# RWKV block on eight cores: the recurrence's stages start in the mix stage, run one pair ahead, and GpSimd takes the last low parts

## The chip, the cores and the metric

One Trainium2 chip, 8 cores, float32 data. The metric is the device time of one call in microseconds, that of the slowest core. All 8 cores run the same program on different 1024 tokens of the input; nothing is exchanged between them.

## The reference, cut to what matters

```python
B, T, C, H = 4, 2048, 512, 2048
xn = layernorm(x)
# attention part
shifted = pad(xn, one token)[:, :-1]
xr, xk, xv = mu_q * xn + (1 - mu_q) * shifted          # q in r, k, v
r, k, v = xr @ Wr.T, xk @ Wk.T, xv @ Wv.T
def step((aa, bb, pp), (kt, vt)):                      # scan over the tokens, per channel
    ww = u + kt;  p = max(pp, ww);  e1 = exp(pp - p);  e2 = exp(ww - p)
    y = (e1 * aa + e2 * vt) / (e1 * bb + e2)
    ww2 = -exp(w) + pp;  p2 = max(ww2, kt);  e1b = exp(ww2 - p2);  e2b = exp(kt - p2)
    return (e1b * aa + e2b * vt, e1b * bb + e2b, p2), y
att = (sigmoid(r) * y) @ Wo.T
# feed-forward part
hidden = fwht(silu(xn @ W1.T) * (xn @ W3.T))           # Walsh-Hadamard over 2048
out = x + att + hidden @ W2.T
```

## The kernel before, in words

Everything is in channel-major tiles of 128 partitions x 512 tokens. Each product is made three times (`three`, lines 628 to 630: high x high, high x low, low x high), because both operands are split into a rounded high part, made by ScalarE, and the rest, the low part, made by a subtraction on VectorE or GpSimd. The program is written by hand for each engine, each in its own fixed order; semaphores join them. It has three stages on TensorE.

- **Mix stage.** 40 units (`mix_unit`), ten rounds of four: K and V for the four groups of 512 tokens, R for the last two groups. A unit is 12 matmuls. The input of unit n is made in three steps: `mix_first(n)` (ScalarE, line 749), `mix_whole(n)` (VectorE, 1053), then `mix_high(n)` (ScalarE, 769) and `mix_low(n)` (VectorE, 1059). The engines' loops do these four units ahead of TensorE. After a round of four units ScalarE copies its four banks to `kvr` (`evacuate`, 778). There are three pairs of banks for this and each round uses two: round 7 (units 28 to 31, K of the last group) has banks 6, 7, 2, 3, and round 8 (units 32 to 35) has 4, 5, 6, 7. So the second half of unit 32 waits until `evacuate(7)` has read bank 6. `W2_AT` puts eight chunks of the folded W2 (8 matmuls each) between units.
- **Up stage.** 8 pairs p of hidden rows; each pair is 7 products ("pieces", in the order 1, 2, 6, 5, 7, 3, 4), each for two halves i, 84 matmuls in all (a Strassen-like scheme). ScalarE copies banks (`copy`), makes Silu (`gate_a`, `gate_b`) and the weights' high parts (`weight_hi`), GpSimd makes sums of weights and low parts (`weight_sums`, `weight_lo`), VectorE adds and multiplies.
- **Down stage.** 20 steps i (16 of W2, 4 of Wo), 24 matmuls each. Step i needs `hs[i % 3]`, whose high halves are made by ScalarE (`hidden_hi`, 893) and low halves by VectorE (`hidden_low`, 1217) or GpSimd (573); and `w_down`.

The recurrence (`wkv(w, stage)`, on VectorE) runs for 8 blocks w of 128 channels x 512 tokens (w 0 to 3 in the first half of the tokens, 4 to 7 = `_A` to `_D` in the second), in stages 0 to 6: 0 the maximum scan (1131, 1132), 1 the exponents (1137 to 1139), 2 and 3 the scans of sums (1145 to 1153), 4 numerator and denominator (1157, 1160), 5 the reciprocal (1163, 1164), 6 the result (1168, 1172). Between stages 1 and 2 ScalarE makes four ACTIVATEs (`exponents`, 844 and 845, and twice `exponentials`, 851). `WKV_UP[p]` and `WKV_DOWN[i]` say which (w, stage) stands in which pair or step; `EXP_DOWN` where ScalarE does its part in the down stage. In ScalarE's order of pair p the exponentials stand ahead of `gate_b(p)` and of `copy(p + 1, 1, ...)`.

## Time and profile before

| what | value |
|---|---|
| median of 3 runs | 441.47 us (441.25 to 442.15) |
| profiled execution's own time | 441.6 us |
| its span (slowest core, core 3) | 439.7 us |
| spans of the cores | 434.9 to 439.7 us |
| TensorE busy | 408.5 us, 93% |
| VectorE, ScalarE, GpSimd busy | 359.1, 269.0, 290.9 us |

The span is from a core's first to its last instruction; 1.9 us of the time lie around it. Core 3 has the longest span, core 5 the second, 439.2 us. Rows are of core 3 where nothing else is said.

### The profile page before, as it was taken

The numbers are of one execution on the slowest core, as the hardware profiler recorded it, in microseconds if no ns is written. First come the engines' busy times: TensorE is split into PE (matmuls) and PEld (weight loads), VectorE is DVE, ScalarE is ACT, GpSimd is POOL, SyncE is SP. The second block draws the span as 40 slices with busy tenths as digits, with TensorE's granted clock in tenths as the row PEclk, the third lists the DMA queues.
The fourth block names the chain that finished last, engine by engine and source line by source line (L and its number), as shares of the span: only waits on it lengthen the run. The fifth ranks groups of instructions, "written<-read, shape, count | busy, mean of one in ns | idle before, by whom it ended". The sixth has DMA issues, their size and how long they took to land.

```text
span 439.7 us, 5391 instructions; the slowest of 8 cores (434.9 to 439.7 us)
## 1 busy us (share of the span) xinstructions
PE 408.5 (93%) x1760; PEld 329.5 (75%) x1760; DVE 359.1 (82%) x425; ACT 269.0 (61%) x441; POOL 290.9 (66%) x226
## 2 busy tenths in 40 slices
PE   0598999999999999799999999999999999899997
PEld 0476878867886887678888888887788887677785
DVE  3654757869988799396998999899898999999914
ACT  3589786787858766854785496477537627342310
POOL 1436953865659999799979989998313736294210
PEclk9899999999999999969999999999999999899999
DMA  7773084037431040415140532417769434321005
GB/s 198 252 184 94 3 191 97 6 91 170 119 95 34 16 113 31 147 45 188 32 163 21 174 95 98 158 47 194 246 220 306 154 112 143 123 72 45 1 0 191
DMA packets 38890, 51.33 MB, mean 117 GB/s; under 512 B 19024, under 2 KB 19280, under 8 KB 38864
## 3 DMA queue, kind: packets, MB, share of 16 engines
q1 hardware_dynamic: 38288, 50.87, 39.4%
q10 hardware_dynamic: 576, 0.14, 0.2%
q8 instruction: 14, 0.23, 0.2%
q14 instruction: 12, 0.10, 0.1%
HBM read 36.32 MB, written 14.68 MB: 116 GB/s over the span
## 4 chain that ended last, share of the span: by engine, by line
PE 50%; POOL 23%; ACT 12%; issue 6%; DVE 4%; DMA 4%; SPq 1%; ACTq 0%; POOLq 0%; DVEq 0%
PE banks L628 16%; PE banks L630 15%; PE banks L629 15%; POOL w_unit L530 6%; POOL w_sums L543 3%; POOL w_sums L546 3%; POOL w_sums L548 3%; POOL w_sums L544 3%; DMA rows<-x_rows 3%; ACT rows L756 2%; POOL w_far L530 1%; POOL w_c L568 1%; DVE res L1319 1%; ACT banks L749 1%; ACT e L851 1%
## 5 line engine op out<-in xcount | busy, mean ns | idle before, releaser
L530 POOL TENSOR_TENSOR w_down<-raw,w_down 128x512 fp32r<-128x512 f32 x20 | 32.1, 1604 | 63.5 <-ACT w_down L811 63.5
L628 PE MATMUL banks<-mix,w_kvr 128*128 128x512 f32 x160 | 64.2, 401 | 6.0 <-DVE mix L1059 3.4
L628 PE MATMUL banks<-w_down,hs 128*128 128x512 f32 x160 | 64.0, 400 | 3.2 <-issue 3.1
L630 PE MATMUL banks<-w_down,hs 128*128 128x512 f32 x160 | 63.3, 396 | 0.0
L629 PE MATMUL banks<-mix,w_kvr 128*128 128x512 f32 x160 | 63.1, 394 | 0.0
L629 PE MATMUL banks<-w_down,hs 128*128 128x512 f32 x160 | 63.0, 394 | 0.0
L630 PE MATMUL banks<-mix,w_kvr 128*128 128x512 f32 x160 | 63.0, 394 | 0.0
L530 POOL TENSOR_TENSOR w_unit<-w_sums,w_unit 128x512 fp32r<-128x512 f32 x32 | 49.6, 1577 | 7.9 <-ACT w_unit L811 7.9
L1059 DVE TENSOR_TENSOR mix<-banks,mix 128x512 fp32r<-128x512 f32 x40 | 27.4, 686 | 25.8 <-ACT mix L769 25.6
L628 PE MATMUL banks<-x_sums,w_unit 128*128 128x512 f32 x96 | 38.7, 403 | 2.9 <-ACT one L870 2.9
L628 PEld LDWEIGHTS banks<-mix,w_kvr 128*128 128x128 f32 x160 | 30.4, 190 | 14.2 <-issue 3.8
L628 PEld LDWEIGHTS banks<-w_down,hs 128*128 128x128 f32 x160 | 30.4, 190 | 11.9 <-issue 5.6
L629 PE MATMUL banks<-x_sums,w_unit 128*128 128x512 f32 x96 | 38.5, 401 | 0.0
L630 PE MATMUL banks<-x_sums,w_unit 128*128 128x512 f32 x96 | 38.3, 399 | 0.0
L628 PE MATMUL banks<-x_straight,w_unit 128*128 128x512 f32 x96 | 37.4, 390 | 0.8 <-ACT five L870 0.8
L769 ACT ACTIVATE mix<-banks 128x512 fp32r<-128x512 f32 x40 | 24.2, 606 | 22.1 <-DVE banks L1053 14.2
L629 PE MATMUL banks<-x_straight,w_unit 128*128 128x512 f32 x96 | 37.4, 389 | 0.0
L630 PE MATMUL banks<-x_straight,w_unit 128*128 128x512 f32 x96 | 37.4, 389 | 0.0
L630 PEld LDWEIGHTS banks<-w_down,hs 128*128 128x128 f32 x160 | 30.4, 190 | 7.0
L555 POOL TENSOR_TENSOR w_parts<-w_a,w_parts 128x1024 fp32r<-128x1024 f32 x8 | 20.0, 2497 | 23.6 <-ACT w_parts L818 21.9
L630 PEld LDWEIGHTS banks<-mix,w_kvr 128*128 128x128 f32 x160 | 30.5, 190 | 6.7
L629 PEld LDWEIGHTS banks<-w_down,hs 128*128 128x128 f32 x160 | 30.5, 191 | 6.6
(132 smaller groups left out, 1066.2 us busy)
## 6 DMA issues: line engine op xcount, KB each, us to landing
raw<-units_w SPq DMA_DIRECT2D x32, 256.0 KB, 3.3
hid<-hidden_late SPq DMA_DIRECT2D x16, 512.0 KB, 5.2
w_a<-w_chunks SPq DMA_DIRECT2D x8, 512.0 KB, 4.7
w_turned<-w_c SPq DMA_DIRECT2D x8, 512.0 KB, 5.7
hidden_late<-one SPq DMA_DIRECT2D x16, 256.0 KB, 3.6
hidden_late<-hid_b SPq DMA_DIRECT2D x16, 256.0 KB, 3.4
raw<-w_turned SPq DMA_DIRECT2D x16, 256.0 KB, 3.7
raw<-units SPq DMA_DIRECT2D x12, 256.0 KB, 4.9
```

Of the source, the lines that this page charges most:

```text
L530: pool.tensor_tensor(to[:, 1, :], split_source(name), to[:, 0, :].bitcast(f32), ALU.subtract)\
L543: pool.tensor_tensor(to[:, 1, :], w3[:, near], w3[:, far], ALU.add).then_inc(sums_made, 1)
L544: pool.tensor_tensor(to[:, 2, :], w1[:, near], w3[:, near], ALU.subtract).then_inc(sums_made, 1)
L546: pool.tensor_tensor(to[:, 0, :], to[:, 1, :], w1[:, near], ALU.subtract).then_inc(sums_made, 1)
L548: pool.tensor_tensor(to[:, 3, :], w1[:, far], to[:, 0, :], ALU.subtract).then_inc(sums_made, 1)
L555: pool.tensor_tensor(*chunk_split(c), ALU.subtract).then_inc(w2_lo, 1)
L628: pe.matmul(to, a_hi, b_hi, start=first, stop=False, skip_group_check=True)
L629: pe.matmul(to, a_hi, b_lo, start=False, stop=False, skip_group_check=True)
L630: return pe.matmul(to, a_lo, b_hi, start=False, stop=last, skip_group_check=True)
L756: act.activation(a, a, ACT.Identity, bias=shift[:, g, t:t + 1], scale=rstd[:, g, t:t + 1])\
L769: act.activation(mix[:, n % AHEAD, 0, :], bank[n % MIX_F], ACT.Copy).then_inc(mix_hi, 1)
L1059: dve.tensor_tensor(m[:, 1, :], bank[n % MIX_F], m[:, 0, :].bitcast(f32), ALU.subtract)\
```

## The change

Four things are changed.

1. Blocks of the recurrence are moved forward. `WKV_MIX` puts stages 0 to 3 of block 0 into VectorE's loop of the mix stage, behind units 27, 28, 32 and 34, and `EXP_MIX` its four ACTIVATEs into ScalarE's loop at n = 30, which is just ahead of `evacuate(7)`. In the up stage each pair now does what the next pair did.
2. The down stage has blocks 5 to 7 and stages 2 to 6 of block 4, a stage pair at a time, over steps 2 to 16.
3. The low parts in the four Wo steps (16 to 19), of both halves, go from VectorE to GpSimd, all but the last one.
4. The load of the Hadamard matrix goes from ScalarE's queue to SyncE's, behind four loads of weights.

```diff
-WKV_UP = [([(w, 0)], [(w, 1), (w - 1, 5)], [(w - 1, 6)]) if p % 2 == 0 else ([(w, 2)], [(w, 3), (w, 4)], [])
-          for p in range(PAIRS) for w in [p // 2]]
-WKV_UP[0] = ([(0, 0)], [(0, 1)], [])
+WKV_MIX = {27: (0, 0), 28: (0, 1), 32: (0, 2), 34: (0, 3)}
+EXP_MIX = 30
+WKV_UP = [([(w, 0)], [(w, 1), (w - 1, 5)], [(w - 1, 6)]) if p % 2 else ([(w, 2)], [(w, 3), (w, 4)], [])
+          for p in range(PAIRS) for w in [(p + 1) // 2]]
+WKV_UP[0] = ([], [(0, 4)], [])
...
-            5: [(_A, 2), (_A, 3)], 6: [(_A, 4), (_A, 5)], 7: [(_A, 6), (_C, 0), (_C, 1)],
+            6: [(_C, 0), (_C, 1)], 7: [(_B, 2), (_B, 3)], 8: [(_B, 4)], 9: [(_B, 5), (_B, 6)],
...
-EXP_DOWN = {4: _A, 5: _B, 8: _C, 11: _D}
-
-GPSIMD_DOWN = range(4, 16)
+EXP_DOWN = {2: _A, 4: _B, 7: _C, 11: _D}
+
+GPSIMD_DOWN = [(i, h) for i in range(4, ND) for h in range(HALVES) if (h or i >= FT) and (i, h) != (ND - 1, 1)]
...
             load_raw(3)
+            sp.dma_start(had[:, :], hadamard).then_inc(had_loaded, 16)
...
-            act.dma_start(had[:, :], hadamard).then_inc(had_loaded, 16)
...
                 if n in (28, 30, 32):
                     input_hi(n // 2 - 14)
+                if n == EXP_MIX:
+                    exponents(0)
+                    exponentials(0, 0)
+                    exponentials(0, 1)
...
-                        if stage == 1:
+                        if stage == 1 and w < UP_W:
                             exponents(w)
...
             hidden_hi(2, 0)
             hidden_hi(2, 1)
+            exponents(EXP_DOWN[2])
+            exponentials(EXP_DOWN[2], 0)
+            exponentials(EXP_DOWN[2], 1)
...
                     fold(W2_AT.index(n + 1))
+                if n in WKV_MIX:
+                    wkv(*WKV_MIX[n])
```

On ScalarE, around the end of round 7 (the `kvr<-banks` copies), the order before was this, from the high part of unit 34 on:

```order
L769 ACTIVATE mix<-banks 128x512
L749 ACTIVATE banks<-xt_own,one_less_mu 128x512
L838 ACTIVATE x_straight<-xt_own 128x1024
L778 ACTIVATE kvr<-banks 128x512 x4
L769 ACTIVATE mix<-banks 128x512
```

and now it is this:

```order
L773 ACTIVATE mix<-banks 128x512
L753 ACTIVATE banks<-xt_own,one_less_mu 128x512
L842 ACTIVATE x_straight<-xt_own 128x1024
L848 ACTIVATE e<-z 128x1024
L849 ACTIVATE e<-z 128x1024
L855 ACTIVATE e<-e 128x1024 x2
L782 ACTIVATE kvr<-banks 128x512 x4
L773 ACTIVATE mix<-banks 128x512
```

Four ACTIVATEs of 1024 columns now stand between the high part of unit 34 and the copies of round 7.

On VectorE, from the last of unit 32's steps on (`mix_whole(32)`, loop n = 27), the changed kernel has this; the two rows of `pab`, the two of `z` and the copy to `state` are new, the rest stood there before in the same order:

```order
L1063 SCALAR_TENSOR_TENSOR banks<-xt_own,vec,banks 128x512
L1141 COPY pab<-state 128x1
L1142 SCALAR_TENSOR_TENSOR pab<-decay,state,kvr 128x512
L1069 TENSOR_TENSOR mix<-banks,mix 128x512
L1063 SCALAR_TENSOR_TENSOR banks<-xt_own,vec,banks 128x512
L1055 TENSOR_TENSOR w_b<-banks,w_a 128x8x64
L1056 TENSOR_TENSOR w_b<-banks,w_a 128x8x64
L1147 SCALAR_TENSOR_TENSOR z<-pab,decay,kvr 128x512
L1148 SCALAR_TENSOR_TENSOR z<-kvr,vec,pab 128x512
L1149 COPY state<-pab 128x1
L1069 TENSOR_TENSOR mix<-banks,mix 128x512
```

So the low parts of units 32 and 33 and the whole of unit 34 come behind five more instructions.

On VectorE in the down stage, before, between the low parts (`hs`) of steps 9 and 10 (rows 281 to 286 of its program):

```order
L1217 TENSOR_TENSOR hs<-hid,hs 128x512
L1157 TENSOR_TENSOR z<-e,pab 128x1024
L1160 TENSOR_TENSOR z<-z,e 128x1024
L1163 RECIPROCAL z<-z 128x512
L1164 COPY state<-pab 128x2
L1217 TENSOR_TENSOR hs<-hid,hs 128x512
```

and now, between the low parts of a step with stage 4, of the next, with stages 5 and 6, and of the one behind it:

```order
L1227 TENSOR_TENSOR hs<-hid,hs 128x512
L1167 TENSOR_TENSOR z<-e,pab 128x1024
L1170 TENSOR_TENSOR z<-z,e 128x1024
L1227 TENSOR_TENSOR hs<-hid,hs 128x512
L1173 RECIPROCAL z<-z 128x512
L1174 COPY state<-pab 128x2
L1178 SCALAR_TENSOR_TENSOR z<-z 128x512
L1182 SCALAR_TENSOR_TENSOR kvr<-kvr,z 128x512
L1227 TENSOR_TENSOR hs<-hid,hs 128x512
```

Stage 4 and the reciprocal no longer lie between the same two low parts.

## Rows read from the trace of the kernel before

A row of a stretch gives its bounds and length in us, then the busy us and the number of instructions of PE, PEld, DVE, ACT and POOL, the granted clock, the DMA engines' share and GB/s. A row of a timeline gives start and length in us, engine, line and instruction, and in brackets the idle time before it and what ended that.

**Rows 1.** The page's busy line of each engine; then stretches of core 3.
```profile
PE 408.5 (93%) x1760; PEld 329.5 (75%) x1760; DVE 359.1 (82%) x425; ACT 269.0 (61%) x441; POOL 290.9 (66%) x226
180.00:190.00 10.00, 7.13 (x27) 5.54 (x26) 4.73 (x5) 8.78 (x12) 7.51 (x7) 0.83 0.61 206
190.00:200.00 10.00, 10.00 (x38) 8.06 (x38) 8.63 (x9) 5.11 (x10) 9.84 (x9) 0.82 0.00 0
```
**Rows 2.** TensorE's first instructions behind its gaps, from the timeline.
```profile
135.74 0.50 PE L628 MATMUL banks<-mix,w_kvr 128*128 128x512 f32 x1 [0.62 <-ACT kvr L778]
137.77 0.49 PE L669 MATMUL banks<-w_parts,had_r 128*128 128x512 f32 x1 [0.37 <-POOL w_parts L555]
173.42 0.47 PE L628 MATMUL banks<-x_straight,w_unit 128*128 128x512 f32 x1 [0.80 <-ACT five L870]
187.45 0.77 PE L628 MATMUL banks<-x_sums,w_unit 128*128 128x512 f32 x1 [2.87 <-ACT one L870]
317.09 0.47 PE L628 MATMUL banks<-x_sums,w_far 128*128 128x512 f32 x1 [0.58 <-DVE three L1190]
377.22 0.47 PE L628 MATMUL banks<-w_down,hs 128*128 128x512 f32 x1 [1.79 <-issue]
```
**Rows 3.** ScalarE around the copies of round 7.
```profile
133.04 0.60 ACT L769 ACTIVATE mix<-banks 128x512 fp32r<-128x512 f32 x1 [0.25 <-DVE banks L1053]
135.11 2.05 ACT L778 ACTIVATE kvr<-banks 128x512 f32<-128x512 f32 x4
```
**Rows 4.** VectorE from unit 32's low part to unit 34's whole.
```profile
128.73 0.69 DVE L1059 TENSOR_TENSOR mix<-banks,mix 128x512 fp32r<-128x512 f32 x1 [0.67 <-ACT mix L769]
129.80 0.75 DVE L1053 SCALAR_TENSOR_TENSOR banks<-xt_own,vec,banks 128x512 f32<-128x512 f32 x1 [0.38 <-ACT banks L749]
132.26 0.75 DVE L1053 SCALAR_TENSOR_TENSOR banks<-xt_own,vec,banks 128x512 f32<-128x512 f32 x1
```
**Rows 5.** VectorE: the maximum scan and the exponents, contended and not.
```profile
282.54 6.95 DVE L1132 TENSOR_TENSOR_SCAN pab<-decay,state,kvr 128x512 f32<-128x512 f32 x1
330.23 1.28 DVE L1132 TENSOR_TENSOR_SCAN pab<-decay,state,kvr 128x512 f32<-128x512 f32 x1
331.55 0.75 DVE L1137 SCALAR_TENSOR_TENSOR z<-pab,decay,kvr 128x512 f32<-128x512 f32 x1
332.21 1.79 DVE L1138 SCALAR_TENSOR_TENSOR z<-kvr,vec,pab 128x512 f32<-128x512 f32 x1
```
**Rows 6.** GpSimd where that scan would now stand.
```profile
131.83 1.31 POOL L567 TENSOR_TENSOR w_a<-w_b 128x512 f32<-128x512 f32 x1 [5.05 <-DVE w_b L1046]
```
**Rows 7.** ScalarE in pair 0 of the up stage.
```profile
181.31 2.01 ACT L851 ACTIVATE e<-e 128x1024 f32<-128x1024 f32 x2
183.34 1.28 ACT L880 ACT_TABLE_LOAD   x1
186.73 1.06 ACT L870 ACTIVATE one<-banks 128x512 f32<-128x512 f32 x2
```
**Rows 8.** GpSimd: pair 1's first low parts.
```profile
177.39 2.57 POOL L530 TENSOR_TENSOR w_unit<-raw,w_unit 128x512 fp32r<-128x512 f32 x2
```
**Rows 9.** VectorE ahead of step 10 of the down stage.
```profile
370.65 2.21 DVE L1160 TENSOR_TENSOR z<-z,e 128x1024 f32<-128x1024 f32 x1
372.90 3.35 DVE L1163 RECIPROCAL z<-z 128x512 f32<-128x512 f32 x1
376.44 0.68 DVE L1217 TENSOR_TENSOR hs<-hid,hs 128x512 fp32r<-128x512 f32 x1
```
**Rows 10.** The two parts of the down stage, as stretches.
```profile
319.90:369.40 49.50, 49.50 (x217) 40.38 (x215) 46.64 (x51) 27.73 (x41) 20.55 (x13) 1.00 0.59 191
369.40:436.40 67.00, 63.76 (x265) 50.27 (x264) 53.88 (x54) 18.79 (x31) 26.14 (x17) 0.97 0.21 69
```
**Rows 11.** ScalarE and VectorE at the start.
```profile
22.91 0.30 ACT L917 ACTIVATE had_r<-had 128x128 fp32r<-128x128 f32 x1
14.71 0.69 DVE L1020 BATCH_NORM_STATS2 stats<-rows 128x6 f32<-128x512 f32 x1 [4.31 <-DMA rows<-x_rows]
```

More of the change, by code:

```diff
@@ L329, in wait_hidden_lo @@
         def wait_hidden_lo(eng, i):
-            gpsimd = len([j for j in GPSIMD_DOWN if j <= i])
+            gpsimd = len([j for j, _ in GPSIMD_DOWN if j <= i])
             eng.wait_ge(hid_lo, HALVES * (i + 1) - gpsimd)
@@ L620, in _ @@
                 weight_lo(DOWN[i])
-                if i in GPSIMD_DOWN:
-                    hidden_low(i, 1)
+                for h in range(HALVES):
+                    if (i, h) in GPSIMD_DOWN:
+                        hidden_low(i, h)
         @block.tensor
@@ L1310, in _ @@
             for i in range(2, ND):
-                hidden_low(i, 0)
-                if i not in GPSIMD_DOWN:
-                    hidden_low(i, 1)
+                for h in range(HALVES):
+                    if (i, h) not in GPSIMD_DOWN:
+                        hidden_low(i, h)
                 for w, stage in WKV_DOWN.get(i, ()):
```

7 lines of the change are left out of this document (3 added, 4 removed).

## The prediction

> **What bounds the kernel now.** I read first the busy line and TensorE's stretches [rows 1]: TensorE is busy 93% of the span, no other engine over 82%, so a change counts only where it takes away or adds a gap of TensorE. A matmul of 128x512 takes 49.5 / 217 = 0.228 us from start to start in a stretch without a gap (first row of [rows 10]). Then the timeline of TensorE's gaps [rows 2]. There is one in the mix stage that ScalarE ends (0.62 us, unit 32 waits for the copy of round 7), one that GpSimd ends (0.37), then in pair 0 of the up stage 0.80 us, in pair 1 2.87 us, in the last pair 0.58, and in the down stage 1.79 us at step 10 and several smaller ones. The gap of 2.87 us costs more than itself: between 180 and 200 us the granted clock is 0.83 and 0.82 [rows 1], so part of it is at the lower of the two levels, 1.2 instead of 2.4 GHz, behind an engine that stood idle. 27 + 38 = 65 matmuls fit into 20 us where 20 / 0.228 = 88 would have; less one for the instructions that straddle a bound counted twice, 24 x 0.228 = 5.5 us are lost, 2.87 by waiting and 2.6 by the clock. I take both together as the price of such a gap on this core.
>
> **The mix stage: a loss.** Two queues are made longer there, and TensorE waits for the second.
>
> First VectorE [rows 4]. Before, unit 34's whole (1053, 132.26 us) let ScalarE make its high part at 133.04 [rows 3]. Now stages 0 and 1 stand ahead of it. Stage 0 is the scan; it takes 1.28 us or 6.95 us [rows 5]. The long one ran while GpSimd was at work. Which one comes here is told by GpSimd: before 131.83 us it had waited 5.05 us for the fold of a chunk [rows 6], and the fold comes behind stage 0, so at 128 to 129.3 us GpSimd is idle. I take 1.28 us. VectorE's idle 0.67 and 0.38 us there [rows 4] take up most of it: 0.2 us of delay is left. Stage 1 is 0.75 us and 0.75 to 1.79 us [rows 5] and a small copy, and falls when GpSimd has begun: 1.5 to 2.5 us. Together unit 34's whole is 1.7 to 2.7 us later; I take 1.9, nearer to the lower end, since GpSimd is at work beside the second of the two only.
>
> The Trainium skill ("SBUF — State Buffer", section "Who interferes with whom") says that a VectorE instruction with two SBUF inputs and a GpSimd instruction that reads SBUF exclude one another, and that the first to issue keeps the port for the whole instruction. By that rule even a contended scan waits for one GpSimd instruction only, 1.28 + 1.31 = 2.6 us, and the loss here could grow by 1.3 us at most. The trace does not agree, with its 6.95 us, so I keep 5.7 us more as the bound.
>
> Then ScalarE. `exponents(0)` and `exponentials(0, ...)` are four ACTIVATEs of 1024 columns; a pair of them takes 2.01 us [rows 7], so 3.9 us with their overlap. They stand directly ahead of the copies of round 7, which began at 135.11 us [rows 3]. These begin now at 135.11 + 1.9 + 3.9 = 140.9 us. Queued behind them are the four copies and the high parts of units 35 and on. TensorE waits for the first copy with the second half of unit 32: it went on at 135.74, 0.63 us behind the copies' start, and goes on now at about 141.5. That is 5.8 us more; the GpSimd gap of 0.37 behind it [rows 2] vanishes, so 5.4 us. Bounds: 5.2 (VectorE's 1.7) to 6.2 (2.7), with a contended scan 11.
>
> The gap is then about 6.4 us long. The trace of before has no such gap in the middle of the program; the nearest cost 2.6 us in clock on core 3, and less on core 5 (below). I take 2.0 us, bounds 0.9 and 3.4 (the latter if the lower clock holds for twice 3.4 us of work).
>
> What is late next: stages 2 and 3 (behind units 32 and 34) are two scans of at least 1.28 us and two products of about 0.7, 4 to 6 us on a VectorE that now also waits for ScalarE. TensorE's stall hides most of that, since the mixes run four units ahead; but the high part of unit 38 and the copies of round 8 come late, and unit 36's second half needs these. I take 0.6 us, bounds 0 (VectorE free of GpSimd) and 1.8.
>
> **The start of the up stage: the gain of that.** In pair 0 ScalarE has the four ACTIVATEs and two table loads, to Exp and back to Silu (1.28 us each), ahead of `gate_b` and of the copy `one<-banks` at 186.73 us, for which TensorE waited until 187.45 [rows 2, 7]. All of it goes: 4 + 2.6 = 6.5 us of ScalarE, more than the gap. The gap of 2.87 us and its clock go, 5.5 us on core 3. The 0.80 us of pair 0 I do not count: VectorE's scan ahead of the sum goes, but pair 1's first low part from GpSimd was ready only at about 178.7 us (half of the row that starts at 177.39 [rows 8]), and TensorE began pair 1 at about 173.42 + 24 x 0.228 = 178.9 (the last two pieces of pair 0 behind its gap [rows 2]). The wait would move there. Bounds 0 and 0.8, I take 0.1.
>
> In pairs 1 to 6 the same pieces stand one pair earlier, with the same neighbours. Value 0, hidden by TensorE, which had only the small gaps there; if GpSimd is no longer ahead after pair 0, up to 1 us.
>
> **The last pair.** Now (4, 0), (4, 1), (3, 5), (3, 6) stand in pair 7, in place of (3, 2), (3, 3), (3, 4). The reciprocal of 3.35 us [rows 9] takes the place of stage 4, and stage 6 comes newly ahead of `add_gate_b`, whose product frees a bank of step 0. The gap of 0.58 us [rows 2] stays; I add 0.6 us, bounds 0 and 1.5.
>
> **The down stage: a gain.** TensorE waits for step 10 at 377.22, and VectorE makes that step's low part at 376.44, behind stage 4, the reciprocal (372.90, 3.35 us) and a copy [rows 9]. A step of 24 matmuls is 24 x 0.228 = 5.5 us, and stage 4 (two instructions of 2.2 us) with stage 5 is 4.4 + 3.35 + 0.3 = 8.1 us, more than a step. The change splits these, so that the fullest step has the low part, the reciprocal, its copy and two products of about 0.7: 0.7 + 3.6 + 1.4 = 5.7 us, and the others less; and it takes four stages of blocks 3 and 4 out of the stage. The stage lasts 116.5 us [rows 10] for 480 matmuls, which make 109.4: 7.1 us are lost, all of it behind step 8. I take 5.6 of them as gained; 1.5 stay with the first matmul of each step and the end. Bounds 3.5 (GpSimd's share holds some) and 6.6. I take the same for the other cores. The low parts of the Wo steps on GpSimd cost nothing: it is busy 26.14 of the last 67 us [rows 10]. Without that cover each would be 1.3 us [rows 6] on a step.
>
> **The load of the matrix.** It is needed at 22.91 us, and VectorE waits 4.31 us for the rows of group 1 until 14.71 us [rows 11]. Ahead of these lie 2.5 MB of loads; the matrix's 64 KB are 2.5% of that, 0.4 us of 14.7. It leaves that traffic: a gain of 0.2, bounds 0 and 0.4.
>
> **The sum.** Loss: 5.4 + 2.0 + 0.6 + 0.6 = 8.6 us. Gain on core 3: 5.5 + 0.1 + 5.6 + 0.2 = 11.4, net 2.8. Core 5 has the second longest span, 439.2 us. I bound its gain in pair 1 from below by the wait alone, 2.9, and from above by 5.5, and take 3.8: 9.7 in all, net 1.1. Then core 5 is the slowest, 439.2 - 1.1 = 438.1 us of span, with the 1.9 us around it 440.0. The profiled execution had 441.6, the median is 441.47, 0.13 less, which is inside what I can tell. Forecast: 440.0 us. A measurement of this kernel can tell about 0.2% (0.9 us) from no change.
>
> **Rivals.**
> - *No stall at unit 32* (0.11). If ScalarE's four ACTIVATEs found an idle place, the loss would be 0.6 and the gain 9.7 to 11.4: 431 to 432 us. For it speaks that ScalarE is only 61% busy; against it, that the place is fixed in its order, directly ahead of the copies that TensorE waited for already.
> - *The scan in the mix stage is contended* (0.12), slower than before. At units 27 and 28 GpSimd works after all; the scan takes 6.95 us in place of 1.28 and the stall grows by up to 5.7: 445 to 446 us. It decides from a scan of over about 2.7 us on. For it: scans in the up stage were long. Against: [rows 6].
> - *GpSimd or ScalarE holds the down stage instead* (0.08): 2 of the 5.6 us are gained, 443.6 us.
> - *The clock costs little and unit 36 nothing* (0.07): the loss is 6.9 or less, 436 to 438 us.
> - *As forecast* (0.62), range 437.5 to 443.
>
> Within the forecast I give 0.36 to faster, 0.15 to no change that can be told and 0.11 to slower. With the rivals: faster 0.54, same 0.15, slower 0.31. The range of 8 in 10 leaves out most of the two far rivals: 434 to 444.5 us.
>
> **What would show it.** Right: a gap of some 6 us of TensorE at unit 32, ended by ScalarE's `kvr` copy, with a lower clock behind it; no gap in pair 1, and one pair of table loads fewer; no gap of over 1 us in the down stage; the scan in the mix stage at 1.3 us. Wrong: if the copies of round 7 begin at 135 to 136 us, the whole loss is misjudged; if the gap in pair 1 stays, GpSimd's weights were behind it; if step 10 still waits, the low parts were held by something else than the reciprocal.

## The result, and the profile after

The change makes the kernel a little slower: 443.45 us (median of 20 runs, 441.95 to 444.89) against 441.8 us (20 runs of the kernel before on the same chip). The ratio is 1.0033, 95% interval 1.002 to 1.0047. Medians are of all runs; some, two of the 20 of the kernel before among them (480 us), fell in a slower state, and ratios and intervals, here and below, are of the others. The time lies inside the range of the prediction, but on the other side of no change: a gain was forecast, 440.0 us, and a loss came.

The profiled execution took 443.12 us. Its spans are 435.0 to 441.3 us; core 7 has the longest, core 5 the second (441.1). Rows after are of core 7 where nothing else is said. The page's busy line of it:

```profile
PE 407.0 (92%) x1760; PEld 328.6 (74%) x1760; DVE 354.8 (80%) x418; ACT 267.0 (60%) x439; POOL 302.0 (68%) x233
```

These are stretches of the same core, with the columns of [rows 1]. The last two are the two parts of the down stage:

```profile
134.00:144.00 10.00, 4.01 (x12) 2.88 (x11) 6.06 (x7) 8.96 (x13) 9.92 (x10) 0.73 0.25 52
144.00:154.00 10.00, 10.00 (x43) 8.17 (x42) 8.13 (x13) 5.20 (x9) 2.52 (x3) 0.93 0.00 1
180.00:190.00 10.00, 9.93 (x44) 7.88 (x43) 6.40 (x10) 4.67 (x10) 9.84 (x13) 1.00 0.16 36
190.00:200.00 10.00, 10.00 (x46) 8.29 (x45) 8.49 (x8) 6.34 (x12) 9.92 (x9) 1.00 0.51 175
325.40:376.30 50.90, 50.65 (x218) 40.75 (x217) 48.38 (x51) 28.37 (x41) 24.40 (x15) 1.00 0.63 202
376.30:438.00 61.70, 61.70 (x265) 49.73 (x264) 42.86 (x41) 18.89 (x31) 34.42 (x21) 1.00 0.19 62
```

Where the reader of [rows 1] saw 27 + 38 matmuls in 180 to 200 us, there are 44 + 46 now: the gap of pair 1 is gone, clock and all. The second part of the down stage takes 61.7 us in place of the 67.0 of [rows 10], for the same 265 matmuls, and TensorE is busy in all of it. (It could be shorter still: 61.7 / 265 is 0.233 us a matmul, where [rows 10] gave 49.5 / 217 = 0.228. More on that below.) And in 134 to 144 us TensorE begins 12 matmuls only.

TensorE's gaps from the mixes' end on, to be read against [rows 2]:

```profile
140.77 0.79 PE L632 MATMUL banks<-mix,w_kvr 128*128 128x512 f32 x1 [5.99 <-ACT kvr L782]
...
172.12 0.50 PE L632 MATMUL banks<-x_sums,w_unit 128*128 128x512 f32 x1 [1.19 <-POOL w_unit L533]
...
174.35 0.50 PE L632 MATMUL banks<-x_sums,w_unit 128*128 128x512 f32 x1 [0.58 <-POOL w_unit L533]
...
212.33 0.47 PE L632 MATMUL banks<-x_sums,w_unit 128*128 128x512 f32 x1 [0.51 <-ACT one L874]
...
250.98 0.47 PE L632 MATMUL banks<-x_sums,w_unit 128*128 128x512 f32 x1 [0.33 <-ACT one L874]
...
282.83 0.47 PE L632 MATMUL banks<-x_sums,w_far 128*128 128x512 f32 x1 [1.65 <-POOL w_far L533]
...
322.64 0.47 PE L632 MATMUL banks<-x_sums,w_far 128*128 128x512 f32 x1 [1.45 <-DVE three L1200]
...
328.67 0.50 PE L632 MATMUL banks<-w_down,hs 128*128 128x512 f32 x1 [0.25 <-DVE hid_b L1221]
```

There is one gap of 5.99 us at unit 32, none from there to the end of the mixes, and then seven small ones, 5.96 us together: two in pair 0, one each in pairs 2, 4, 5 and 7, one in the down stage.

**The stages.** A profile of one core is not enough here: the cores' spans differ by 3 to 7 us in every profiled execution, and half of that is there already at unit 32, which begins between 131.1 and 134.3 us after the change. So each stage is measured on all eight cores, from the start of its first matmul to that of the next stage's first, and the mean is taken. "Unit 32" is from its first half's first matmul to its second half's, "down" from the down stage's first matmul to the start of its last; the 3.7 us from there to the end of the span are in no column.

| mean over 8 cores, us | to unit 32 | unit 32 | to up stage | pairs 0, 1 | pairs 2 to 6 | pair 7 | down | span |
|---|---|---|---|---|---|---|---|---|
| before | 133.01 | 1.59 | 23.02 | 44.32 | 96.37 | 19.44 | 116.00 | 437.46 |
| after | 132.72 | 7.66 | 24.43 | 40.84 | 98.49 | 20.03 | 110.46 | 438.36 |
| difference | -0.29 | +6.07 | +1.41 | -3.48 | +2.12 | +0.59 | -5.54 | +0.90 |

Gains of 9.3 us are eaten by losses of 10.2. The mean span grows by 0.9 us, the longest (439.7 to 441.3) by 1.6. Core 7 is the longest by what its down stage takes, 112.25 us, where the other seven take 110.2: behind the gap at 328.67 its matmuls start 0.233 us apart until the end, theirs 0.229. How exact such a mean is, executions of the same stages show: e2_down_alone and e10_had_alone below have the program of the kernel before in the mixes and the up stage, and the three agree within 0.6 us in the column "pairs 2 to 6", 0.3 in "pair 7" and 1.4 in the start.

**The mix stage in rows.** ScalarE, to be read against [rows 3]:

```profile
134.29 0.60 ACT L773 ACTIVATE mix<-banks 128x512 fp32r<-128x512 f32 x1 [2.67 <-DVE banks L1063]
...
136.35 1.05 ACT L848 ACTIVATE e<-z 128x1024 f32<-128x1024 f32 x1
137.29 1.05 ACT L849 ACTIVATE e<-z 128x1024 f32<-128x1024 f32 x1
138.24 1.99 ACT L855 ACTIVATE e<-e 128x1024 f32<-128x1024 f32 x2
140.14 2.04 ACT L782 ACTIVATE kvr<-banks 128x512 f32<-128x512 f32 x4
```

VectorE, to be read against [rows 4, 5]: the scan, the two exponents, and the whole of unit 34.

```profile
126.87 1.27 DVE L1142 TENSOR_TENSOR_SCAN pab<-decay,state,kvr 128x512 f32<-128x512 f32 x1
...
130.49 0.74 DVE L1147 SCALAR_TENSOR_TENSOR z<-pab,decay,kvr 128x512 f32<-128x512 f32 x1
131.15 1.78 DVE L1148 SCALAR_TENSOR_TENSOR z<-kvr,vec,pab 128x512 f32<-128x512 f32 x1
...
133.52 0.74 DVE L1063 SCALAR_TENSOR_TENSOR banks<-xt_own,vec,banks 128x512 f32<-128x512 f32 x1
```

This is the mechanism of the prediction, piece by piece. The scan took 1.27 us and found GpSimd idle; the second exponent was contended (1.78); unit 34's whole is 1.26 us later than in [rows 4], the four ACTIVATEs of 1024 columns take 140.14 - 136.35 = 3.79 us, and the copies of round 7 begin 5.03 us later than in [rows 3]. (Core 7 was at unit 32 at 133.26 us, core 3 before at 133.60, so against TensorE each delay is 0.34 us longer.) TensorE went on 0.63 us behind the copies' start, as before. The granted clock fell to the lower level, 1.2 GHz, in the gap and rose behind it: the first 11 matmuls took 4.79 us from start to start in place of 11 x 0.227 = 2.50, 2.3 us lost.

**Pair 0 in rows.** GpSimd, low parts of the first weights:

```profile
154.55 3.48 POOL L533 TENSOR_TENSOR w_unit<-raw,w_unit 128x512 fp32r<-128x512 f32 x2 [7.95 <-ACT w_unit L815]
...
169.79 6.76 POOL L533 TENSOR_TENSOR w_unit<-w_sums,w_unit 128x512 fp32r<-128x512 f32 x3
```

GpSimd stood idle for 7.95 us for ScalarE's first high part of a weight, which stands in ScalarE's order at unit 34, behind the late steps of the mixes. It came into pair 0 late, and TensorE waited for its low parts at 172.12 and 174.35.

**Pair 5 in rows.** VectorE around the gap at 282.83:

```profile
266.84 8.32 DVE L1142 TENSOR_TENSOR_SCAN pab<-decay,state,kvr 128x512 f32<-128x512 f32 x1
275.08 1.25 DVE L1188 TENSOR_TENSOR one<-one,banks 128x512 f32<-128x512 f32 x2
...
278.13 3.33 DVE L1173 RECIPROCAL z<-z 128x512 f32<-128x512 f32 x1
...
282.01 1.27 DVE L1200 TENSOR_TENSOR three<-banks,five 128x512 f32<-128x512 f32 x2
```

And GpSimd beside that scan:

```profile
265.50 1.45 POOL L533 TENSOR_TENSOR w_far<-raw,w_far 128x256 fp32r<-128x256 f32 x2
266.91 5.09 POOL L533 TENSOR_TENSOR w_unit<-w_sums,w_unit 128x512 fp32r<-128x512 f32 x4
271.96 0.74 POOL L546 TENSOR_TENSOR w_sums<-raw 128x256 f32<-128x256 f32 x1
272.66 0.73 POOL L547 TENSOR_TENSOR w_sums<-raw 128x256 f32<-128x256 f32 x1
273.34 0.73 POOL L549 TENSOR_TENSOR w_sums<-w_sums,raw 128x256 f32<-128x256 f32 x1
274.15 1.54 POOL L551 TENSOR_TENSOR w_sums<-raw,w_sums 128x256 f32<-128x256 f32 x1
```

The timeline names GpSimd's `w_far` as what ended the gap at 282.83. That instruction ended at 266.95; what came last is VectorE's first `three<-banks,five`, done at about 282.64, 0.2 us ahead of the matmul. It stands behind the scan, which took 8.32 us where it takes 1.27 us alone. All seven instructions of GpSimd from 266.91 to 274.07 ran meanwhile at their full speed (1.27 and 0.73 us each), each beginning a little before the end of the one ahead. The first that did not is the last row, at 274.15, 0.08 us behind the end of the one it needs the result of; there the scan went through, and ended 1.1 us later.

The scan of 6.95 us in [rows 5] ended in the same place: GpSimd's third `w_sums` there ended at 288.40 us, and the scan at 289.49. It had begun at 282.54, when GpSimd was already 1.3 us into its seven instructions. So the scan of 8.32 us is one that VectorE came to 1.4 us earlier in GpSimd's order; where it ended was set by GpSimd both times.

The column "pairs 2 to 6" goes with the length of these scans on every core. In us, from the traces of all cores:

| core | before: pairs 2, 4, 6 | after: pairs 1, 3, 5 |
|---|---|---|
| 0 | 6.70, 6.91, 6.90 | 1.82, 2.43, 8.31 |
| 1 | 5.42, 6.66, 6.91 | 1.81, 8.32, 6.95 |
| 2 | 6.72, 6.89, 6.92 | 1.82, 8.32, 6.93 |
| 3 | 5.48, 6.67, 6.95 | 1.80, 2.46, 8.33 |
| 4 | 5.47, 6.66, 6.92 | 1.81, 8.33, 6.94 |
| 5 | 6.94, 6.90, 6.90 | 1.81, 1.28, 8.32 |
| 6 | 7.02, 6.99, 6.96 | 1.81, 8.32, 6.94 |
| 7 | 6.99, 2.26, 1.57 | 1.78, 2.47, 8.32 |

Before, no scan took over 7.02 us. After, each core has exactly one of 8.3 us in pair 3 or 5, and every core needs 98.4 to 98.6 us for pairs 2 to 6, against 95.8 to 97.0 before. That holds of more than one execution: of the 24 cores of the kernel before, e2_down_alone and e10_had_alone, four have a scan of 8.2 to 8.4 us in pairs 2 to 6, and they take 97.4 to 98.4 us where the other 20 take 95.6 to 97.0; after the change and in e3_last_pair it is 15 cores of 16.

**The start in rows**, to be read against [rows 11] (ScalarE, then VectorE):

```profile
23.34 0.29 ACT L920 ACTIVATE had_r<-had 128x128 fp32r<-128x128 f32 x1
```

```profile
15.14 0.69 DVE L1030 BATCH_NORM_STATS2 stats<-rows 128x6 f32<-128x512 f32 x1 [4.38 <-DMA rows<-x_rows]
```

Both are 0.43 us later than on core 3 before, but the cores of one execution differ by 2 us here. In the mean over the eight cores the second instruction begins at 14.62 us before and at 14.21 after.

### The profile page after: what moved, and what is told of

It is laid out like the page before. It is cut to its first block, busy times and chain, and to the rows that moved or that the text cites. A ratio compares the mean times of both kernels' runs of the same rounds, so it can differ in the third digit from the quotient of the medians.

```text
span 441.3 us, 5389 instructions; the slowest of 8 cores (435.0 to 441.3 us)
## 1 busy us (share of the span) xinstructions
PE 407.0 (92%) x1760; PEld 328.6 (74%) x1760; DVE 354.8 (80%) x418; ACT 267.0 (60%) x439; POOL 302.0 (68%) x233
## 4 chain that ended last, share of the span: by engine, by line
PE 49%; POOL 20%; ACT 10%; DVE 9%; issue 6%; DMA 4%; SPq 1%; POOLq 0%; ACTq 0%; DVEq 0%
PE banks L632 15%; PE banks L634 15%; PE banks L633 15%; POOL w_unit L533 7%; POOL w_sums L546 3%; DMA rows<-x_rows 3%; POOL w_sums L547 2%; POOL w_sums L549 2%; POOL w_sums L551 2%; DMA hid<-hidden_late 2%; ACT rows L760 2%; POOL w_far L533 2%; ACT banks L753 1%; DVE banks L1063 1%; DVE res L1331 1%
## 5 line engine op out<-in xcount | busy, mean ns | idle before, releaser
L533 POOL TENSOR_TENSOR w_down<-raw,w_down 128x512 fp32r<-128x512 f32 x20 | 29.8, 1492 | 51.9 <-ACT w_down L815 51.7
L632 PE MATMUL banks<-x_sums,w_unit 128*128 128x512 f32 x96 | 37.8, 394 | 2.6 <-POOL w_unit L533 1.8
L815 ACT ACTIVATE w_down<-raw 128x512 fp32r<-128x512 f32 x20 | 12.6, 631 | 44.3 <-PE banks L634 44.1
L634 PE MATMUL banks<-x_sums,w_unit 128*128 128x512 f32 x96 | 37.4, 389 | 0.0
L633 PE MATMUL banks<-x_sums,w_unit 128*128 128x512 f32 x96 | 37.4, 389 | 0.0
```

The source lines that it names most:

```text
L533: pool.tensor_tensor(to[:, 1, :], split_source(name), to[:, 0, :].bitcast(f32), ALU.subtract)\
L632: pe.matmul(to, a_hi, b_hi, start=first, stop=False, skip_group_check=True)
L633: pe.matmul(to, a_hi, b_lo, start=False, stop=False, skip_group_check=True)
L634: return pe.matmul(to, a_lo, b_hi, start=False, stop=last, skip_group_check=True)
L815: act.activation(split_place(name)[:, 0, :], split_source(name), ACT.Copy).then_inc(split_hi, 1)
```

## The experiments

Each was timed in five rounds beside the kernel before, on one chip for those of one call. "Before" in the table is the kernel before of the same call; stages as above.

| kernel | median, before, us | ratio (95%) | unit 32 | to up | pairs 0, 1 | 2 to 6 | pair 7 | down | span |
|---|---|---|---|---|---|---|---|---|---|
| e1_exp31 | 442.51, 442.35 | 1.0004 (0.9993 to 1.0015) | 4.16 | 26.61 | 40.48 | 98.08 | 21.72 | 110.73 | 439.06 |
| e2_down_alone | 438.49, 442.35 | 0.9912 (0.9892 to 0.9933) | 1.65 | 22.97 | 44.23 | 96.93 | 19.44 | 112.63 | 435.36 |
| e3_last_pair | 443.80, 442.35 | 1.0020 (1.0006 to 1.0034) | 7.98 | 24.67 | 40.84 | 98.46 | 20.13 | 110.58 | 439.69 |
| e4_u0_33 | 442.66, 442.35 | 1.0008 (0.9998 to 1.0019) | 7.61 | 24.49 | 38.38 | 98.19 | 21.11 | 110.48 | 437.14 |
| e5_late_mix | 439.56, 441.98 | 0.9941 (0.9921 to 0.9960) | 1.65 | 22.97 | 45.93 | 96.59 | 20.49 | 110.74 | 434.83 |
| e6_late_before | 433.70, 441.98 | 0.9813 (0.9791 to 0.9835) | 1.55 | 22.98 | 41.08 | 97.61 | 19.45 | 109.73 | 428.97 |
| e7_no_up_scan | 440.62, 441.98 | 0.9966 (0.9951 to 0.9981) | 7.78 | 24.57 | 40.86 | 95.20 | 20.30 | 110.98 | 436.99 |
| e8_no_tables | 441.28, 441.98 | 0.9984 (0.9968 to 1.0001) | 8.04 | 24.63 | 40.85 | 96.59 | 19.90 | 110.21 | 437.61 |
| e9_late_u0 | 434.96, 441.89 | 0.9840 (0.9822 to 0.9857) | 1.69 | 22.99 | 44.09 | 96.24 | 19.32 | 109.74 | 430.64 |
| e10_had_alone | 441.30, 441.89 | 0.9993 (0.9983 to 1.0003) | 1.45 | 22.97 | 43.91 | 96.61 | 19.72 | 116.23 | 436.99 |
| e11_lows_as_before | 433.18, 441.89 | 0.9808 (0.9792 to 0.9824) | 1.77 | 23.00 | 40.70 | 97.60 | 19.39 | 109.65 | 429.18 |

### The stall at unit 32: e1_exp31

ScalarE's four ACTIVATEs one loop later, behind the copies of round 7:

```diff
-EXP_MIX = 30
+EXP_MIX = 31
```

> The changed kernel with block 0's four ACTIVATEs one unit later in ScalarE's loop (EXP_MIX 31: behind the copies of round 7 and the high part of unit 35). Theory A (the queue on ScalarE ahead of the copies makes the 6 us gap at unit 32 and the lower clock behind it): the gap shrinks from 6.15 to 1 to 2.5 us (VectorE's delay of about 1.3 us stays), the clock stays at its upper level, the stage of the mixes ends 5 to 7 us earlier, and the time is 5 to 7 us under the changed kernel's, 436 to 438 us. Rival B (the up stage is held by GpSimd whatever TensorE does in the mixes): the up stage gets longer by what the mixes give back, and the time falls by under 2.5 us, 441 to 443 us.

TensorE's gaps of the mixes in its profile (core 2):

```profile
136.45 0.64 PE L632 MATMUL banks<-mix,w_kvr 128*128 128x512 f32 x1 [2.74 <-ACT kvr L782]
152.70 0.50 PE L632 MATMUL banks<-mix,w_kvr 128*128 128x512 f32 x1 [1.66 <-ACT kvr L782]
```

The time is 0.9 us under the changed kernel's by the medians, 1.3 by the ratios, where theory A had 5 to 7; rival B's range holds it. The gap at unit 32 shrinks to 2.74 us, still more than the 0.62 of [rows 2], as VectorE's stages 0 and 1 stand ahead of unit 34's whole as they did (it begins at 132.99 us on this core, and ScalarE had waited 2.67 us for it); and a new one of 1.66 us stands at unit 36, where the copies of round 8 are late. Unit 32 and the stretch behind it together take 30.77 us against 32.09 after and 24.61 before: 1.3 of 7.5 us come back, and pair 7 takes 1.7 us more. The exact place in ScalarE's order is a small part of the loss; that the work stands at units 27 to 34 at all is most of it.

### The down stage alone: e2_down_alone

Mixes and up stage as before; from the change only the spread order of the down stage, two steps later since the blocks are not ahead, and GpSimd's low parts:

```diff
-WKV_MIX = {27: (0, 0), 28: (0, 1), 32: (0, 2), 34: (0, 3)}
+WKV_MIX = {}
...
+            8: [(_C, 0), (_C, 1)], 9: [(_B, 2), (_B, 3)], 10: [(_B, 4)], 11: [(_B, 5), (_B, 6)],
+            12: [(_D, 0), (_D, 1)], 13: [(_C, 2), (_C, 3)], 14: [(_C, 4)], 15: [(_C, 5), (_C, 6)],
+            16: [(_D, 2), (_D, 3)], 17: [(_D, 4)], 18: [(_D, 5), (_D, 6)]}
```

> The kernel before in the mix and up stages (nothing of the recurrence in the mixes, no pair ahead); of the change only the down stage's even table with GpSimd's low parts, shifted by two steps since four stages more lie in it. Theory A (the down stage's gaps come from stage 4 and the reciprocal between the same two low parts, and the rest of the change only costs): the gaps of steps 10 to 16 go, 5 us of the 7.1 are gained, 436 to 437.5 us. Rival B (the gain of the down stage comes from the four stages that were moved out of it): VectorE is too full with these, gaps of 1 to 2 us come back at steps 12 to 18, and at most 2 us are gained, 439.5 to 441 us.

The ratio is 0.9912: this part of the change alone is worth 3.9 us, and the down stage 3.4. One gap is left, in step 19 (core 6):

```profile
427.71 0.47 PE L633 MATMUL banks<-w_down,hs 128*128 128x512 f32 x1 [2.26 <-issue]
```

It waits for the low part of `kvr` behind the last block's stage 6 on VectorE, which has no pause before that. The gain lies between the two theories. So most of the gain of the down stage, 3.4 of 5.5 us, needs no stage moved out of it: it comes from the order, which keeps stage 4 and the reciprocal of a block out of the same step, together with GpSimd's low parts, which were not tried apart from it here. The other 2.2 need VectorE ahead at the end.

### The last pair: e3_last_pair

Stages 0 and 1 of block 4 out of pair 7, into step 2, all of the down stage one step later:

```diff
+WKV_UP[PAIRS - 1] = ([], [(PAIRS // 2 - 1, 5)], [(PAIRS // 2 - 1, 6)])
...
+WKV_DOWN = {2: [(_A, 0), (_A, 1)], 3: [(_B, 0), (_B, 1)], 4: [(_A, 2), (_A, 3)], 5: [(_A, 4)], 6: [(_A, 5), (_A, 6)],
```

> The changed kernel with stages 0 and 1 of block 4 taken from pair 7 into step 2 of the down stage (the down table one step later). Theory A (the scan of 6.1 us, which runs beside GpSimd, makes the gap of 1.45 us at the last piece and the 0.25 us at step 0): both gaps are under 0.4 us and the time is 1.3 to 2 us under the changed kernel's. Rival B (the reciprocal of block 3 and the landing of the hidden rows make them): the gaps stay within 0.5 us of what they were and the time is the same within 0.5 us.

The mean of pair 7 stays (20.13 against 20.03). It is made in another way: five cores need 19.0 to 19.5 us, and cores 1, 4 and 5 19.8, 22.0 and 23.3, with a new gap, the longest this one of core 4:

```profile
321.51 0.47 PE L633 MATMUL banks<-x_straight,w_unit 128*128 128x512 f32 x1 [2.64 <-ACT five L875]
```

So the scan of block 4 in pair 7 is not what the 0.6 us hang on, as rival B had it; e7_no_up_scan below leaves that scan out too, and pair 7 takes 20.30. Why those three cores wait for ScalarE's copy there stays open.

### The gaps of pair 0: e4_u0_33

The high part of the first weight one unit earlier on ScalarE:

```diff
-                for u, at in ((0, 34), (3, 36), (1, 37), (2, 38)):
+                for u, at in ((0, 33), (3, 36), (1, 37), (2, 38)):
```

> The changed kernel with the first two high parts of pair 0's weights one unit earlier in ScalarE's loop (at unit 33, not 34). Theory A (GpSimd waited 8 us for them and is 2.5 us later against TensorE in pair 0 than before, which makes the gaps of 1.35 and 0.75 us in pair 0): GpSimd's wait falls to 3 to 5 us, both gaps are under 0.4 us, and the time is 1.5 to 2 us under the changed kernel's. Rival B (the gaps come from GpSimd's own length beside VectorE): GpSimd starts earlier but the gaps move to pair 1 or stay, and the time is the same within 0.7 us.

GpSimd's waits for the high parts of weights, first after, then in this kernel (core 1); columns: total us, times, longest:

```profile
POOL w_unit L533 <- ACT w_unit L815: 12.8, 4, 8.0
```

```profile
POOL w_unit L533 <- ACT w_unit L815: 9.1, 4, 4.2
```

Pairs 0 and 1 take 38.38 us, which is 168 x 0.228 = 38.3: every gap of theirs is gone, 2.5 us gained. 1.1 us come back as a longer pair 7, and the mean span falls by 1.2, the ratio by 0.0025, which is 1.1 us; theory A had 1.5 to 2. The gaps of pair 0 are GpSimd's start, and that was held by the mixes' steps on ScalarE.

### Block 0 later: e5_late_mix

Stages 0 and 1 behind units 34 and 35, the four ACTIVATEs behind the high part of the last unit, stages 2 to 4 in pair 0:

```diff
-WKV_MIX = {27: (0, 0), 28: (0, 1), 32: (0, 2), 34: (0, 3)}
-EXP_MIX = 30
+WKV_MIX = {34: (0, 0), 35: (0, 1)}
+EXP_MIX = 38
...
-WKV_UP[0] = ([], [(0, 4)], [])
+WKV_UP[0] = ([], [(0, 2)], [(0, 3), (0, 4)])
```

> The changed kernel, but of block 0 only stages 0 and 1 stand in the mixes, and late (VectorE behind units 34 and 35, ScalarE's four ACTIVATEs at 38, where both stood idle before); stages 2 to 4 stand in pair 0. Pairs 1 to 7 and the down stage as in the changed kernel. Theory A (each engine's gap at unit 32 comes from the place alone, and the up stage then gives back 2 to 3 us): unit 32 goes on within 0.5 us of the kernel before, pairs 0 and 1 last 39 to 41 us (44.3 before), pairs 2 to 6 last 98 to 99 us (96.4 before), the down stage 110.5 us; in all 7 us less, 434 to 436 us. Rival B (pairs 0 and 1 need the time that TensorE's stall in the mixes gave to GpSimd): pairs 0 and 1 last over 43 us, and the time is over 438 us.

The whole loss of the mixes goes (unit 32 at 1.65 us, the rest at 22.97, both as before). Pairs 0 and 1 take 45.93 us, 5.1 more than after, as rival B had it, by this gap of pair 1 (core 5; on the others it is as long, on some in the last piece of pair 0):

```profile
182.88 0.50 PE L632 MATMUL banks<-x_straight,w_unit 128*128 128x512 f32 x1 [3.56 <-POOL w_unit L533]
```

Stages 2 to 4 of block 0 are now all in pair 0, beside GpSimd's first weights, and GpSimd's low parts for pair 1 come late.

Pairs 2 to 6 take 96.59 us here, as before and not as after (98.49), and only one core has a scan of 8.3 us in them (three others one of 7.2 to 8.0). Their program is that of the changed kernel, one pair ahead. So it isn't the moved pieces as such that cost 2 us there; they cost it when the stop ahead of them is gone.

### The rows of before with block 0's first two stages in the mixes: e6_late_before

e2_down_alone with the mixes of e5_late_mix; pair 0 holds nothing of the recurrence, the others what they held before:

```diff
+WKV_MIX = {34: (0, 0), 35: (0, 1)}
+EXP_MIX = 38
...
-WKV_UP[0] = ([(0, 0)], [(0, 1)], [])
+WKV_UP[0] = ([], [], [])
```

> The run e2_down_alone with block 0's stages 0 and 1 late in the mixes as in e5_late_mix, and nothing of it in pair 0. It takes the gap of pair 1 away and leaves pairs 1 to 7 as before. Theory A (behind that gap of 2.9 us and its lower clock GpSimd and VectorE had caught up; without it TensorE waits for them in pairs 2 to 6): pairs 0 and 1 last 4 to 5.5 us less than before (39 to 40.5 us), pairs 2 to 6 last 1.5 to 2.5 us more than before (98 to 99 us), and the time is 2 to 3 us under e2_down_alone, 435 to 436.5 us. Rival B (the 2.1 us more of pairs 2 to 6 in the changed kernel come from the pieces that stand one pair earlier): pairs 2 to 6 last 96 to 97 us here, and the time is 4 to 5 us under e2_down_alone, 433.5 to 434.5 us.

Ratio 0.9813, 8.3 us faster than the kernel before. The mixes cost nothing, pairs 0 and 1 gain 3.2 us, pairs 2 to 6 lose 1.2, the down stage gains 6.3 and has no gap in its last step. The mean of pairs 0 and 1 hides two kinds of cores: six take 39.9 us, cores 0 and 4 44.6, with this gap in pair 1 (core 4):

```profile
197.09 0.47 PE L633 MATMUL banks<-x_sums,w_far 128*128 128x512 f32 x1 [2.63 <-DVE three L1198]
```

VectorE is late there because of one instruction. VectorE beside GpSimd in pair 1, two groups of rows of core 0:

```profile
179.29 6.97 DVE L1153 COPY pab<-state 128x2 f32<-128x2 f32 x1
```

```profile
179.01 5.14 POOL L534 TENSOR_TENSOR w_unit<-w_sums,w_unit 128x512 fp32r<-128x512 f32 x4
184.07 0.78 POOL L547 TENSOR_TENSOR w_sums<-raw 128x256 f32<-128x256 f32 x1
184.76 0.78 POOL L548 TENSOR_TENSOR w_sums<-raw 128x256 f32<-128x256 f32 x1
185.45 0.78 POOL L550 TENSOR_TENSOR w_sums<-w_sums,raw 128x256 f32<-128x256 f32 x1
186.32 1.14 POOL L552 TENSOR_TENSOR w_sums<-raw,w_sums 128x256 f32<-128x256 f32 x1
```

A copy of two columns took 6.97 us and ended at 186.26, in the same place as the scan above: when the third of GpSimd's `w_sums` had ended at 186.24 and the fourth had not begun. On core 4 it is the product behind that copy, with 6.50 us; the six cores without the gap have no such instruction. In pairs 2 to 6 too the long scan sets the stretch: the five cores with one of 8.3 us (cores 1, 2, 3, 5, 6) take 98.1 to 98.4 us for pairs 2 to 6, core 0 with one of 8.20 us 97.4, and the two without any (4 and 7) 96.2. One long scan is worth about 2 us. The mean of 97.61 us lies between theory A (98 to 99) and rival B (96 to 97): without the stop of pair 1 the rows of before lose as well, but less than the changed kernel's.

### The scans of the up stage: e7_no_up_scan

The maximum scan of blocks 1 to 4 is left out, with a copy of one column in its place, so the recurrence of these blocks isn't computed:

```diff
-                    dve.tensor_tensor_scan(after[0], decay_c.to_broadcast([P, N]), k, state[:, c, 0:1],
-                                           ALU.add, ALU.max).then_inc(wkv_step, 1)
+                    if 1 <= w <= UP_W:
+                        dve.tensor_copy(pab[:, 0, 1:2], k[:, 0:1]).then_inc(wkv_step, 1)
+                    else:
+                        dve.tensor_tensor_scan(after[0], decay_c.to_broadcast([P, N]), k, state[:, c, 0:1],
+                                               ALU.add, ALU.max).then_inc(wkv_step, 1)
```

> The changed kernel with the maximum scan of blocks 1 to 4 (pairs 1, 3, 5, 7) left out; a copy of one column stands in its place. Its result isn't the recurrence's. Theory A (the scan, made long by GpSimd's work beside it, makes VectorE late at the last pieces of pairs 5 and 7): pairs 2 to 6 last 96 to 96.7 us instead of 98.5, pair 7 19.2 to 19.5 instead of 20.0, no gap over 0.7 us there, and the time is 2.5 to 3.5 us under the changed kernel's. Rival B (GpSimd or ScalarE sets the pace of the up stage, and the scan only lies beside it): pairs 2 to 6 stay within 0.5 us, and the time within 1 us.

Pairs 2 to 6 take 95.20 us, the same on every core: 420 matmuls, 0.227 us each, no gap at all. All 3.3 us that are lost there after are gone with the maximum scans, also those whose gaps ScalarE's copy `one` ended. Pair 7 stays at 20.30.

### The table loads: e8_no_tables

The exponentials of blocks 1 to 3 are left out, with constant copies of the same size in their place, so pairs 1, 3 and 5 have no table loads:

```diff
-                act.activation(of_e[:, 2 * i:2 * i + 2, :], of_e[:, 2 * i:2 * i + 2, :], ACT.Exp, scale=-1.0)\
+                act.activation(of_e[:, 2 * i:2 * i + 2, :], of_e[:, 2 * i:2 * i + 2, :],
+                               ACT.Copy if 1 <= w < UP_W else ACT.Exp, scale=0.0 if 1 <= w < UP_W else -1.0,
+                               bias=0.5 if 1 <= w < UP_W else 0.0)\
```

> The changed kernel with the exponentials of blocks 1 to 3 replaced by constant copies of the same size, so that pairs 1, 3 and 5 have no table loads (six of 1.28 us fewer). Its result isn't the recurrence's. Theory A (the loads, ahead of gate_b and of the next pair's copies on ScalarE, make the gaps of 0.67 and 0.49 us at the third piece of pairs 2 and 4 and GpSimd's waits of 1.6 us): these gaps and waits go, pairs 2 to 6 last 97 to 97.5 us instead of 98.5. Rival B (VectorE's lateness makes the loss): these gaps go but the gap of 1.8 us in pair 5 stays or grows, and pairs 2 to 6 last 98 us or more.

Pairs 2 to 6 take 96.59 us in the mean, but 95.2 to 99.1 by core. The scans of pairs 3 to 7 are at most 6.4 us in this kernel. So it isn't told apart what a table load costs by its own 1.28 us and what by the moment at which it lets the next scan meet GpSimd; together they are 1.9 of the 3.3 us.

### The faster one with an early first weight: e9_late_u0

e6_late_before with the edit of e4_u0_33.

> The run e6_late_before with the first two high parts of pair 0's weights one unit earlier on ScalarE (unit 33). Theory A (GpSimd is behind TensorE in pair 0 there, gaps of 0.8 and 0.7 us, because it starts its low parts late): it starts earlier by up to 1 us, the two gaps shrink by 1 us together, time 0.5 to 1.5 us under e6_late_before. Rival B (GpSimd was never waiting there for ScalarE, its own length beside VectorE makes the gaps): no change within 0.5 us, 433.2 to 434.2 us.

1.3 us slower than e6_late_before by the medians (1.7 by the mean span), where theory A had it faster. Pairs 0 and 1 take 44.09 us in place of 41.08, pairs 2 to 6 96.24 in place of 97.61, and only one core (6) has a scan of over 7 us (8.25). The first gap of pair 0 grew from 0.6 to 0.7 us to 1.6 to 1.7, why was not shown; and every core now has a gap of 1.9 us in pair 1, behind a copy of two columns that takes 5.9 us there beside GpSimd. A gap in pair 1 in place of one in pairs 2 to 6, but the larger of the two. So the edit that took 2.5 us off pairs 0 and 1 in e4_u0_33 adds 3.0 here: where an instruction of VectorE meets GpSimd's run counts for more than how early GpSimd starts.

### The Hadamard matrix alone: e10_had_alone

The kernel before with part 4 of the change and nothing else:

```diff
+            sp.dma_start(had[:, :], hadamard).then_inc(had_loaded, 16)
...
-            act.dma_start(had[:, :], hadamard).then_inc(had_loaded, 16)
```

> The kernel before with only the load of the Hadamard matrix moved to SyncE's queue. Theory A (its 64 KB leave the traffic ahead of group 1's rows): 0 to 0.4 us less, which is within what can be told: ratio 0.999 to 1.000. Rival B (behind four loads of weights it lands after 22.9 us, and ScalarE waits): 0.5 us or more longer.

0.9993, interval 0.9983 to 1.0003: nothing that this measurement can tell. The ratio leaves room for the 0.2 us of the prediction. ScalarE does not wait for the matrix longer than before: its copy `had_r<-had` begins at 22.41 us in the mean over the cores, before at 22.82.

### GpSimd's low parts of the Wo steps: e11_lows_as_before

e6_late_before with these low parts on VectorE again:

```diff
-GPSIMD_DOWN = [(i, h) for i in range(4, ND) for h in range(HALVES) if (h or i >= FT) and (i, h) != (ND - 1, 1)]
+GPSIMD_DOWN = [(i, 1) for i in range(4, FT)]
```

> The run e6_late_before with the low parts of the Wo steps back on VectorE. Theory A (VectorE still has stages of block 7 in steps 16 to 18, and these low parts would stand between or ahead of them): the last steps get gaps, the down stage lasts 111 to 113 us instead of 109.7, time 1 to 3 us over e6_late_before. Rival B (VectorE has room enough, and GpSimd's low parts beside it only make its instructions longer): the down stage stays within 0.5 us of 109.7.

The down stage takes 109.65 us, which is 480 matmuls without a gap, as with the low parts on GpSimd (109.73). That is rival B: part 3 of the change is worth nothing here. The same on every core, 109.65 us: without a gap in the stage no core has the spacing of 0.233 us. The median, 433.18 us, is the lowest of all kernels, 0.9808 of the kernel before, and not to be told from e6_late_before. The busy line of its page (VectorE is busy for longer than in any other row here, 370.6 us, of which part is the waiting of scans and copies beside GpSimd), and the longest gap in its up stage, 2.65 us in pair 1, on cores 2 and 4 (the others have one of 1.6 to 1.8 us in pair 4 or 6, but for core 3):

```profile
PE 402.6 (93%) x1760; PEld 326.6 (76%) x1760; DVE 370.6 (86%) x425; ACT 266.0 (62%) x439; POOL 293.4 (68%) x226
```

```profile
198.82 0.47 PE L633 MATMUL banks<-x_sums,w_far 128*128 128x512 f32 x1 [2.65 <-DVE three L1198]
```

## Why the prediction was wrong

By its own steps, with the mean over the cores against it:

- **The mix stage, 5.4 + 2.0 + 0.6 = 8.0 us: the stall right, the last term not.** 7.48 us measured in all. The 0.6 us for late copies of round 8 came to nothing: no core has a gap of over 0.2 us behind unit 32 in the mixes. The stall's parts hold: 5.03 us of delay for the copies against the 5.8 forecast, since unit 34's whole came 1.26 us later and not 1.9 (the scan was free, as taken from GpSimd's idle time, and hid in VectorE's pauses), and 2.3 us of clock against 2.0.
- **The start of the up stage, a gain of 3.9 (core 5) to 5.6 us (core 3): the mechanism right, the size not.** The gap of pair 1 and its clock are gone. The gain is 3.48 in the mean, 2.88 on core 5 and 4.35 on core 3. The prediction kept the gap of pair 0 (0.80) and took it as the same; there are two now, 1.77 us, since the mixes' delay reached GpSimd through ScalarE's first high part. Their removal in e4_u0_33 is worth 2.5 us.
- **"In pairs 1 to 6 the same pieces stand one pair earlier, with the same neighbours. Value 0, hidden by TensorE": this step failed.** It cost 2.12 us, twice the upper bound of 1 us. The neighbours in each engine's own order are the same, but not what the other engine does at that moment. Before, the stop of 2.87 us in pair 1 was a pause in which TensorE waited; most scans behind it took 5.4 to 7.0 us and TensorE waited little for them. Without the stop, one scan on each core took 8.3 us. That the others caught up in the pause is argued, not measured. e7_no_up_scan shows that this stretch's whole loss hangs on the scans, and the cores of e6_late_before with and without a long scan differ by 2 us. That part of the gain in pair 1 was given back here is seen in three kernels: where pairs 0 and 1 are short, pairs 2 to 6 are long (e6_late_before 41.08 and 97.61, e9_late_u0 44.09 and 96.24, before 44.32 and 96.37), and best in e5_late_mix, which has the changed kernel's own pieces in pairs 2 to 6 behind a stop: 45.93 and 96.59. What then decides, core by core, whether a scan is let in early or late was not shown.
- **The last pair, 0.6 us: right in size** (0.59). The step named the reciprocal's and stage 6's new places; e3_last_pair only shows that stages 0 and 1 of block 4 aren't it.
- **The down stage, 5.6 us: the mechanism right**, 5.54, the size in part by luck. Taken from first to last matmul there were 116.00 - 109.65 = 6.35 us to gain in the mean and not 7.1, and more of them came than was said. What is left is one small gap, and on core 7 the wider spacing behind it, 2.0 us. 3.4 us come with the new order and GpSimd's low parts alone (e2_down_alone). The low parts on GpSimd cost nothing, as said, and gain nothing in e11_lows_as_before.
- **The load of the matrix, 0.2 us:** 0.29 in the mean of the start, 0.65 in e10_had_alone; both below the 1.4 us by which that stage's mean varies.

The sum with the measured terms: 7.48 + 0.59 + 2.12 = 10.2 us of loss, 3.48 + 5.54 + 0.29 = 9.3 us of gain. Without the failed step the mean span would have been 1.2 us shorter than before, about what was forecast. Of the rivals, one came by half: unit 36 cost nothing, but the clock did, 2.3 us. There was a stall at unit 32, its scan was not contended, GpSimd and ScalarE didn't hold the down stage. It was the contended scan that was priced for the mixes, found one stage later, where the prediction had put it at nothing because it stood in the profile before.

The prediction weighed the Trainium skill ("SBUF — State Buffer", section "Who interferes with whom") by 1.28 + 1.31 us for a contended scan, one instruction of GpSimd waited for. Some rows agree: in pair 1 after the change the scan waited 0.70 us for the rest of one instruction on core 7 (1.78 us; 1.78 to 1.82 on all cores), and GpSimd's next one then took 2.24 us in place of 1.30. The rows of pair 5 do not: seven instructions were waited for, 8.32 us. The measurement decides: a scan may be let in behind the first instruction, or only at GpSimd's next pause.

## What to carry to other kernels

A gap of the bottleneck engine is also a pause for the others. When it is removed, look for the next place at which they are only just in time, and price it: here 2.1 of 3.5 us came back. For a VectorE instruction beside GpSimd it isn't its own length that counts: in these traces it could wait as long as until GpSimd's next pause. As the upper bound, count the instructions of GpSimd that it can issue without waiting for the one just ahead. And when one part of a change stands in another engine's fixed order ahead of something awaited, try it later before the rest is judged: stages 0 and 1 alone at units 34 and 35, with pairs 1 to 7 left as they were, turned +0.33% into -1.9%.
